# Score biases of five heads moved from VectorE to ScalarE and GpSimd, gate weights in two fp32r parts, and another written-out order, in a two-layer transformer kernel

## The chip, the cores and the metric

One Trainium2 chip. The kernel runs as one program on its 8 cores, with two of the 16 sequences on each core and no traffic between cores. The metric is device time in microseconds (us) of the slowest core.

## What is computed

Each sequence is a 256x128 tile of fp32 (T=256 rows, D=128). It goes through six blocks, each on the layer norm of x and added to x; norms, routing and softmax are in fp32:

```
x = x + 0.5 * ffn0(norm(x))      # 8 experts, top 2 by sigmoid score + bias, hidden 256, relu squared
x = x + attn0(norm(x))           # 16 heads of 8, rotary half, a null key, causal
x = x + 0.5 * ffn0(norm(x))
x = x + 0.5 * ffn1(norm(x))      # 8 experts, softmax over the top 2 gates, hidden 512, relu, biases b1, b2
x = x + attn1(norm(x))           # 16 heads of 8, causal, relative position bias per head on the scores
x = x + 0.5 * ffn1(norm(x))
```

All experts are computed for all rows; a row's gate weight is zero for the experts that it did not choose.

## The kernel before, in words

The two sequences of a core are two streams, s0 and s1, that share the engines. Each engine's work for a stream is a Python generator that stops (`yield`) at the places where the engine may turn to other work. `TURNS`, one string of digits for each engine, is the order written out by hand: digit 0 or 1 takes the next piece of stream 0 or 1, digits 2 and 3 the next piece of set-up work (`prepare`, `split_hi`, `split_lo`). Every engine is strictly in order, and between engines there are only semaphores, so each digit also decides what stands behind what. Stages are numbered n = 0 to 5; s0 runs about half a stage ahead of s1.

**Precision.** Products of the feed-forward layers are three fp32r matmuls (high x high, low x high, high x low), for up (L227 to L229, two hidden blocks of 128 for each step j) and for down (L251, L252, L257). The rounded part of the weights is made once by ScalarE (L969), the rest by VectorE for layer 0 and GpSimd for layer 1 (L976, L978). The rounded part of the hidden values is made by ScalarE (L333), the rest by GpSimd (L356) or VectorE (L394, L397).

**Gate weights.** TensorE makes the gate logits (L266), ScalarE the exponentials (L314, L318), VectorE the rest. In layer 0 VectorE counts for each expert how many others stand ahead of it: greater (L428), equal (L429) and with a lower number (L430), the sum of both (L432), a reduction over 8 columns (L433), and the weight where the count is below 2 (L434). In both layers the weight w is then split into `NPARTS` = 3 bf16 parts, each written three times (L442, and L445 for what is left), TensorE transposes these 72 columns (L274), ScalarE copies them to `wT` (L321), and TensorE multiplies `wT` by a 0/1 matrix `pick` (72x1024, bf16) to spread the weights of two experts over all partitions (L237, 64 matmuls in all); ScalarE copies that to `wb` (L304), and VectorE multiplies the up product by it (L379 in layer 0, L384 in layer 1). Nearly every one of these steps on VectorE waits for the one before it by a semaphore (`link`). The bias b2 of layer 1 goes in by one more matmul with `wT` (L260), for which `prepare` on VectorE splits b2 into three bf16 parts once (L1054 to L1062).

**Attention.** For each head TensorE makes scores twice. First queries by keys (L538, L539, `s1_full`), from which VectorE takes each row's maximum (L726, `maxima`; a one-column copy, L723, carries a wait for every second head). After 8 heads the maxima are put beside the queries (L736, L738), TensorE transposes these (L548) and ScalarE copies them (L630, `q2T`). Then keys by queries, with the maximum subtracted (L566, L567, `s2_full`). In layer 1 VectorE adds the bias table to these scores and writes them to `biased`, one of `NB` = 3 buffers (L790 with 256 columns, L791 with 128), and ScalarE takes the exponential (L646). TensorE multiplies by the values for four heads at a time (L510), ScalarE copies the sums (L597), TensorE turns them back (L578), VectorE divides (L801, L803), TensorE turns that (L583) and applies the output matrix (L588). The scores of a head are put in PSUM bank `BANK[h]`, and TensorE waits until the head before it in that bank has been read:

```
            pe.wait_ge(s.p_raw if f.null else s.s2_biased, earlier[-1])
...
            dve.wait_ge(s.s2_full, H * b + h + 1)
            if h >= NB:
                dve.wait_ge(s.p_raw, H * b + h - NB + 1)
```

**The first stage.** VectorE's first work is `pick`, the norm (L136, L140, L147) and the low parts of the first weights; TensorE turns the normed rows (L168), ScalarE copies them (L175).

## Time and profile before

| | |
|---|---|
| median of 3 runs | 313.53 us (313.18 to 313.73) |
| the profiled execution | 312.55 us, of which its slowest core spans 310.8 us |
| spans of the 8 cores | 307.2 to 310.8 us, granted TensorE clock 0.835 to 0.840 |
| TensorE matmuls | 264.6 us busy, 85% of the span, 1992 |
| TensorE weight loads | 224.2 us, 72% |
| VectorE | 233.3 us, 75%, 856 instructions |
| ScalarE | 192.4 us, 62%, 387 |
| GpSimd | 135.4 us, 44%, 182 |
| chain that ended last | TensorE 58%, VectorE 21%, ScalarE 6%, issue 5%, GpSimd 5% |

A share of busy time is a mean over stages that differ much: in the timeline both streams are in attention at about 61 to 106 us and again at 208 to 252 us, where the granted clock is mostly 0.50, and in feed-forward stages for most of the rest, where it is mostly 1.00. So a saving is read from the place where it is made.

### The profile page before, as it was taken

Reading aid. Unit: us, or ns where it says so; the run is one execution under the profiler, and the core shown is the slowest. Engines: PE = TensorE matmul, PEld = TensorE weight load, DVE = VectorE, ACT = ScalarE, POOL = GpSimd, SP = SyncE. Lnnn points to the kernel's source line nnn. Section 1 sums busy time; section 2 is a strip of 40 time slices with the busy share of each in tenths; the row PEclk is TensorE's granted clock in tenths of the full one; section 3 lists DMA queues with packets and bytes.
Section 4 is the critical chain, followed back from the end, with each engine's and each line's share of the span. In section 5 each row is a group of like instructions: output and inputs, shape, how many; then the busy total and the mean of one; then the engine's idle time right before and its main releaser. Section 6 shows DMA issues by size and latency. Waiting matters only on the chain.

```text
span 310.8 us, 5990 instructions; the slowest of 8 cores (307.2 to 310.8 us)
## 1 busy us (share of the span) xinstructions
PE 264.6 (85%) x1992; PEld 224.2 (72%) x1992; DVE 233.3 (75%) x856; ACT 192.4 (62%) x387; POOL 135.4 (44%) x182
## 2 busy tenths in 40 slices
PE   0389699668989889699999999978779789999995
PEld 0369488437756569588899999946656468999995
DVE  2799975589952488787999687866998847888572
ACT  1579489633646548486768678406528627587762
POOL 1024058860689706042555986431000104638653
PEclk9999779855557589989999999975555859999999
DMA  6999920000000000000499990000000000000000
GB/s 93 286 232 333 209 37 2 0 2 0 3 0 2 0 2 1 0 3 0 57 120 117 123 127 5 2 2 0 2 1 0 2 0 3 0 3 0 3 18 19
DMA packets 15688, 14.07 MB, mean 45 GB/s; under 512 B 1504, under 2 KB 13608, under 8 KB 15656
## 3 DMA queue, kind: packets, MB, share of 16 engines
q1 hardware_dynamic: 15656, 13.68, 25.4%
q8 instruction: 16, 0.26, 0.4%
q14 instruction: 16, 0.13, 0.1%
HBM read 12.36 MB, written 1.31 MB: 44 GB/s over the span
## 4 chain that ended last, share of the span: by engine, by line
PE 58%; DVE 21%; ACT 6%; issue 5%; POOL 5%; DMA 2%; SPq 0%; DVEq 0%; POOLq 0%; ACTq 0%
PE s_banks L227 6%; PE s_banks L257 6%; PE s_banks L228 6%; PE s_banks L229 6%; PE s_banks L251 5%; PE s_banks L252 5%; PE s_banks L510 5%; DVE s_junk L726 4%; PE s_banks L566 3%; PE s_banks L517 2%; DMA ffn_up_raw<-in_up 2%; PE s_banks L237 2%; PE s_banks L528 2%; PE s_banks L538 2%; DVE s_scaled L379 2%
## 5 line engine op out<-in xcount | busy, mean ns | idle before, releaser
L356 POOL TENSOR_TENSOR s_h_lo<-s_h,s_h_hi 128x512 fp32r<-128x512 f32 x56 | 73.7, 1327 | 69.2 <-ACT s_h L338 66.7
L333 ACT ACTIVATE s_h_hi<-s_scaled 128x512 fp32r<-128x512 f32 x96 | 59.7, 631 | 20.1 <-DVE s_scaled L384 14.8
L227 PE MATMUL s_banks<-s_x_hi,ffn_up_hi 128*128 128x256 f32 x192 | 61.0, 318 | 3.6 <-DVE s_scaled L384 1.3
L384 DVE SCALAR_TENSOR_TENSOR s_scaled<-s_banks,b,s_wb 128x256 f32<-128x256 f32 x128 | 54.2, 476 | 12.5 <-PE s_banks L229 8.3
L228 PE MATMUL s_banks<-s_x_lo,ffn_up_hi 128*128 128x256 f32 x192 | 56.1, 292 | 0.0
L229 PE MATMUL s_banks<-s_x_hi,ffn_up_lo 128*128 128x256 f32 x192 | 55.7, 290 | 0.0
L251 PE MATMUL s_banks<-s_h_hi,ffn_down_hi 128*128 128x256 f32 x192 | 50.5, 285 | 0.0
L252 PE MATMUL s_banks<-s_h_hi,ffn_down_lo 128*128 128x256 f32 x192 | 49.7, 282 | 0.0
L338 ACT ACTIVATE s_h<-s_scaled 128x512 f32<-128x512 f32 x76 | 47.1, 621 | 0.0
L227 PEld LDWEIGHTS s_banks<-s_x_hi,ffn_up_hi 128*128 128x128 f32 x192 | 39.0, 203 | 7.5 <-DVE s_scaled L384 3.0
L257 PE MATMUL s_banks<-s_h_lo,ffn_down_hi 128*128 128x256 f32 x192 | 40.2, 292 | 1.2 <-DVE s_h_lo L394 0.9
L228 PEld LDWEIGHTS s_banks<-s_x_lo,ffn_up_hi 128*128 128x128 f32 x192 | 38.9, 203 | 0.1
L229 PEld LDWEIGHTS s_banks<-s_x_hi,ffn_up_lo 128*128 128x128 f32 x192 | 38.7, 202 | 0.0
L251 PEld LDWEIGHTS s_banks<-s_h_hi,ffn_down_hi 128*128 128x128 f32 x192 | 36.3, 189 | 0.0
L252 PEld LDWEIGHTS s_banks<-s_h_hi,ffn_down_lo 128*128 128x128 f32 x192 | 36.3, 189 | 0.0
L159 POOL TENSOR_TENSOR s_vare<-s_mv,first 128x2 f32<-128x2 f32 x12 | 2.6, 215 | 76.7 <-DVE s_mv L140 76.3
L257 PEld LDWEIGHTS s_banks<-s_h_lo,ffn_down_hi 128*128 128x128 f32 x192 | 29.4, 189 | 3.1 <-DVE s_h_lo L394 1.2
L566 PE MATMUL s_banks<-s_q2T,s_kT 26*128 26x256 f32 x64 | 21.2, 521 | 3.3 <-ACT s_oT L597 2.3
L379 DVE SCALAR_TENSOR_TENSOR s_scaled<-s_banks,s_wb 128x512 f32<-128x512 f32 x32 | 21.4, 681 | 3.2 <-PE s_banks L229 1.8
L304 ACT COPY s_wb<-s_banks 128x512 f32<-128x512 f32 x32 | 18.6, 582 | 6.8 <-PE s_banks L237 6.6
L726 DVE CUSTOM_DVE_ANT_0 s_junk<-s_banks,mask,s_null_s 128x128 bf16<-128x128 f32 x64 | 22.8, 412 | 0.0
L510 PE MATMUL s_banks<-s_probs,s_v 128*32 128x256 f32 (+1 forms) x256 | 22.3, 503 | 0.0
(159 smaller groups left out, 533.4 us busy)
## 6 DMA issues: line engine op xcount, KB each, us to landing
ffn_up_raw<-in_up SPq DMA_DIRECT2D x4, 512.0 KB, 9.1
ffn_down_raw<-in_down SPq DMA_DIRECT2D x4, 512.0 KB, 10.1
table_k<-curves_dram SPq DMA_DIRECT2D x16, 128.0 KB, 7.9
table_q<-curves_dram SPq DMA_DIRECT2D x16, 128.0 KB, 9.9
ffn_up_raw<-in_up SPq DMA_DIRECT2D x4, 256.0 KB, 7.3
ffn_down_raw<-in_down SPq DMA_DIRECT2D x4, 256.0 KB, 7.2
curves_dram<-s_curves SPq DMA_DIRECT2D x4, 256.0 KB, 9.1
wqkv<-in_wqkv SPq DMA_DIRECT2D x2, 192.0 KB, 3.3
```

What stands on the lines that cost most here:

```text
L227: mm(u, f.up_hi[:, k, :], m.x_hi[:, :], start=True, stop=False)
L228: mm(u, f.up_hi[:, k, :], m.x_lo[:, :], start=False, stop=False)
L229: last = mm(u, f.up_lo[:, k, :], m.x_hi[:, :], start=False, stop=True)
L251: mm(y, f.down_hi[:, k, :], h, start=k == 0, stop=False)
L252: mm(y, f.down_lo[:, k, :], h, start=False, stop=False)
L257: q = mm(y, f.down_hi[:, k, :], h, start=False, stop=last and i == 1 and f.b2 is None)
L333: nc.scalar.activation(m.h_hi[:, j % NH, :], m.scaled[:, j % NS, :], rounded).then_inc(s.hi_full, 1)
L338: nc.scalar.activation(m.h[:, j % NH, :], m.scaled[:, j % NS, :], rounded).then_inc(s.h_full, 1)
L356: nc.gpsimd.tensor_tensor(m.h_lo[:, j % NH, :], m.h[:, j % NH, :], m.h_hi[:, j % NH, :].bitcast(fp32), ALU.subtract).then_inc(s.lo_pool, 1)
L384: i = v.scalar_tensor_tensor(out=m.scaled[:, j % NS, k * T:(k + 1) * T], in0=s.ps[:, j % NU, k * T:(k + 1) * T], scalar=f.b1[:, 2 * j + k: ...
L510: i = mm(o, w.v[:, t, h, :], w.probs[:, h // 2 % NPR, h % 2, lo:hi], start=t == 0, stop=t == 1)
L726: i = v.tensor_tensor_reduce(out=w.junk[:, h % NJ, lo:hi], in0=s.ps[:, h % 4, lo:hi], in1=f.bias_q(h, t), scale=1.0, scalar=least, op0=ALU ...
```

## The change

1. **Score bias of five heads** (`ROUTED` = 2, 4, 7, 10, 13 of attn1). ScalarE copies the head's scores from PSUM to `biased` two heads ahead of its exponentials (`copy_scores`, `ROUTE_LEAD` = 2), GpSimd adds the table there in two instructions, and VectorE leaves these heads out. TensorE's wait for the bank goes to ScalarE's copy. `NB` is 4 instead of 3.
2. **Gate weights in two fp32r parts**, each written five times (80 columns): one rounding copy and one subtraction in place of three copies and two subtractions. The transposes, `wT`, `pick` and b2 are fp32r instead of bf16; `pick` is 80x8 and is read with a broadcast, b2 is split into two parts, and `ident_bf` goes.
3. **Ties and ranks in one sum**: "equal" and "greater" lie side by side, and the reduction goes over 16 columns instead of adding the two first.
4. **All four TURNS strings are other ones.** Semaphores p_ready and null_exp are renamed from_pool and for_pool.

```diff
-NPARTS = 3
-WR = NPARTS * NPARTS * E
+NPARTS = 2
+WCOPIES = 5
+WR = WCOPIES * NPARTS * E
...
+ROUTED = (2, 4, 7, 10, 13)
+ROUTE_LEAD = 2
...
-NPR, NJ, NB = 4, 4, 3
+NPR, NJ, NB = 4, 4, 4
...
     "vector": (
-        "003333003333333021103030010003033200120021011010011111101111000111000011000110000000000011011111111111111111"
+        "030303033333333023101033020120003300010002100101111111110111010101000100100101000001000001011111111111111111"
...
-            last = mm(s.ps[:, 2, i * T:(i + 1) * T], g.pick[0:WR, 2 * two + i, :], m.wT[0:WR, :], start=True, stop=True)
+            last = mm(s.ps[:, 2, i * T:(i + 1) * T], g.pick[0:WR, 2 * two + i:2 * two + i + 1].broadcast_to([WR, P]), m.wT[0:WR, :], start=True, stop=True)
...
-        i = nc.tensor.transpose(s.ps[0:WR, 1, :].bitcast(bf16)[:, 512 + t * P:512 + (t + 1) * P], m.wparts_flat[:, t, :], g.ident_bf[:, :])
+        i = nc.tensor.transpose(s.ps[0:WR, 1, T + t * P:T + (t + 1) * P].bitcast(fp32r), m.wparts_flat[:, t, :], g.ident_r[:, :])
...
-        v.tensor_tensor(m.ahead[:, :, :, :], other, own, ALU.is_gt)
-        link(v.tensor_tensor(m.tied[:, :, :, :], other, own, ALU.is_equal))
-        link(v.tensor_tensor(m.tied[:, :, :, :].rearrange("p t a b -> p t (a b)"), m.tied[:, :, :, :].rearrange("p t a b -> p t (a b)"),
-                             g.lower[:, :].unsqueeze(1).broadcast_to([P, ST, E * E]), ALU.mult))
-        link(v.tensor_tensor(m.ahead[:, :, :, :], m.ahead[:, :, :, :], m.tied[:, :, :, :], ALU.add))
+        tied = m.ahead[:, :, :, E:2 * E]
+        link(v.tensor_tensor(tied, other, own, ALU.is_equal))
+        v.tensor_tensor(m.ahead[:, :, :, 0:E], other, own, ALU.is_gt)
+        link(v.tensor_tensor(tied, tied, g.lower[:, :].rearrange("p (a b) -> p a b", b=E).unsqueeze(1).broadcast_to([P, ST, E, E]), ALU.mult))
         link(v.tensor_reduce(m.rank[:, :, :], m.ahead[:, :, :, :], AX.X, ALU.add))
...
-    for a in range(NPARTS):
-        i = v.tensor_copy(m.wparts[:, :, :, a, :], m.w[:, :, :].unsqueeze(2).broadcast_to([P, ST, NPARTS, E]))
-        if a < NPARTS - 1:
-            link(i)
-            link(v.tensor_tensor(m.w[:, :, :], m.w[:, :, :], m.wparts[:, :, 0, a, :], ALU.subtract))
-    i.then_inc(s.w_ready, 1)
+    wide = m.w[:, :, :].unsqueeze(2).broadcast_to([P, ST, WCOPIES, E])
+    link(v.tensor_copy(m.wparts[:, :, :, 0, :], wide))
+    v.tensor_tensor(m.wparts[:, :, :, 1, :], wide, m.wparts[:, :, :, 0, :].bitcast(fp32), ALU.subtract).then_inc(s.w_ready, 1)
...
+def routed(h):
+
+    return sum(x <= h for x in ROUTED)
+
+
+def bank_read(s, h):
+
+    return (s.for_pool, 1 + routed(h)) if h in ROUTED else (s.s2_biased, h + 1 - routed(h))
+
+
+def biased_ready(s, h):
+
+    return (s.from_pool, PAIRS + routed(h)) if h in ROUTED else (s.s2_biased, h + 1 - routed(h))
...
+    def copy_scores(h):
+        act.wait_ge(s.s2_full, H * b + h + 1)
+        if h >= NB:
+            act.wait_ge(s.p_raw, H * b + h - NB + 1)
+        nc.scalar.copy(w.biased[:, h % NB, :], s.ps[:, BANK[h], 0:HC]).then_inc(s.for_pool, 1)
...
-            act.wait_ge(s.s2_biased, h + 1)
+            if h + ROUTE_LEAD in ROUTED:
+                copy_scores(h + ROUTE_LEAD)
+                yield
+            act.wait_ge(*biased_ready(s, h))
             src = w.biased[:, h % NB, :]
...
+    else:
+        for h in ROUTED:
+            yield
+            if h == ROUTED[0]:
+                pool.wait_ge(g.load_tables, 16 * 4 * P // COPIES)
+            pool.wait_ge(s.for_pool, 1 + routed(h))
+            at = w.biased[:, h % NB, :]
+            v.tensor_tensor(at[:, 0:T], at[:, 0:T], f.bias_k(h, T), ALU.add)
+            v.tensor_tensor(at[:, T:HC], at[:, T:HC], f.bias_k(h, P), ALU.add).then_inc(s.from_pool, 1)
...
         for h in range(H):
+            if h in ROUTED:
+                continue
             yield
             dve.wait_ge(s.s2_full, H * b + h + 1)
```

Three places of the order. First **VectorE in s1's first feed-forward stage** (n = 0), from the last steps of the ranks on; b_sum, b_part and b_rows are the splitting of b2. Before:

```order
L432 TENSOR_TENSOR s_ahead<-s_ahead,s_tied 128x128
L433 TENSOR_REDUCE s_rank<-s_ahead 128x16
L434 SCALAR_TENSOR_TENSOR s_w<-s_rank,s_glog 128x16
L442 CAST s_wparts<-s_w 128x6x8
L445 TENSOR_TENSOR s_w<-s_w,s_wparts 128x16
L442 CAST s_wparts<-s_w 128x6x8
L445 TENSOR_TENSOR s_w<-s_w,s_wparts 128x16
L442 CAST s_wparts<-s_w 128x6x8
L1049 TENSOR_SCALAR wqkv<-wqkv 128x128
L1050 TENSOR_SCALAR wqkv<-wqkv 128x128
L1051 TENSOR_SCALAR bqkv<-bqkv 128x128
L394 TENSOR_TENSOR s_h_lo<-s_h,s_h_hi 128x512
```

With the change:

```order
L436 TENSOR_TENSOR s_ahead<-s_ahead,first 128x16x8
L437 TENSOR_REDUCE s_rank<-s_ahead 128x16
L438 SCALAR_TENSOR_TENSOR s_w<-s_rank,s_glog 128x16
L446 CAST s_wparts<-s_w 128x10x8
L447 TENSOR_TENSOR s_wparts<-s_w,s_wparts 128x10x8
L399 TENSOR_TENSOR s_h_lo<-s_h,s_h_hi 128x512 x2
L1091 TENSOR_SCALAR b_sum<-b_rows 80x128
L1093 CAST b_part<-b_rows 80x128
L1095 SCALAR_TENSOR_TENSOR b_sum<-b_part,part_rows,b_sum 80x128
L1097 TENSOR_TENSOR b_rows<-b_rows,b_part 80x128
```

The sum of ties and ranks, one part of w and one of b2 are gone, the scaling of the attention weights (wqkv, bqkv) stands further up, and both pieces of `s_h_lo` for s0 stand ahead of b2 (before, the last one stood behind b2 and a `s_scaled`).

Second, **VectorE at the start**, from the first norm on. Before:

```order
L136 BN_STATS s_bn<-s_x 128x6 x2
L140 BN_AGGR s_mv<-s_bn 128x2 x2
L147 TENSOR_SCALAR s_xn<-s_x,s_mv 128x128 x2
L976 TENSOR_TENSOR ffn_up_lo<-ffn_up_raw,ffn_up_hi 128x256
L978 TENSOR_TENSOR ffn_up_lo<-ffn_up_raw,ffn_up_hi 128x256
L976 TENSOR_TENSOR ffn_down_lo<-ffn_down_raw,ffn_down_hi 128x256
L978 TENSOR_TENSOR ffn_down_lo<-ffn_down_raw,ffn_down_hi 128x256
L403 CAST s_x_hi<-s_xT 128x256
L404 TENSOR_TENSOR s_x_lo<-s_xT,s_x_hi 128x256
```

With the change:

```order
L141 BN_STATS s_bn<-s_x 128x6 x2
L145 BN_AGGR s_mv<-s_bn 128x2 x2
L1013 TENSOR_TENSOR ffn_up_lo<-ffn_up_raw,ffn_up_hi 128x256
L152 TENSOR_SCALAR s_xn<-s_x,s_mv 128x128 x2
L1015 TENSOR_TENSOR ffn_up_lo<-ffn_up_raw,ffn_up_hi 128x256
L408 CAST s_x_hi<-s_xT 128x256
L409 TENSOR_TENSOR s_x_lo<-s_xT,s_x_hi 128x256
L1013 TENSOR_TENSOR ffn_down_lo<-ffn_down_raw,ffn_down_hi 128x256
```

The normed rows `s_xn`, which came ahead of all low parts of weights, now stand behind the first half of one.

Third, **ScalarE in attn1** (n = 4), from the copy of s0's second half of `q2T` on. Before:

```order
L630 CAST s0_q2T<-s0_banks 128x512
L646 ACTIVATE s0_probs<-s0_biased_scores 128x384 x9
L630 CAST s1_q2T<-s1_banks 128x512
L646 ACTIVATE s0_probs<-s0_biased_scores 128x384 x3
L630 CAST s1_q2T<-s1_banks 128x512
L646 ACTIVATE s0_probs<-s0_biased_scores 128x384 x2
L597 COPY s0_oT<-s0_banks 128x512
L646 ACTIVATE s1_probs<-s1_biased_scores 128x384 x5
L646 ACTIVATE s0_probs<-s0_biased_scores 128x384 x2
L646 ACTIVATE s1_probs<-s1_biased_scores 128x384 x2
```

With the change:

```order
L653 CAST s0_q2T<-s0_banks 128x512
L620 COPY s0_biased_scores<-s0_banks 128x384
L672 ACTIVATE s0_probs<-s0_biased_scores 128x384 x2
L620 COPY s0_biased_scores<-s0_banks 128x384
L672 ACTIVATE s0_probs<-s0_biased_scores 128x384 x3
L620 COPY s0_biased_scores<-s0_banks 128x384
L672 ACTIVATE s0_probs<-s0_biased_scores 128x384 x3
L620 COPY s0_biased_scores<-s0_banks 128x384
L653 CAST s1_q2T<-s1_banks 128x512
L672 ACTIVATE s0_probs<-s0_biased_scores 128x384 x3
L620 COPY s0_biased_scores<-s0_banks 128x384
L672 ACTIVATE s0_probs<-s0_biased_scores 128x384
```

Each `biased_scores` copy is one routed head; it stands ahead of the exponentials of the head two before it. The copies of s1's `q2T` keep their place among the exponentials to within one.

## Rows read from the trace of the kernel before

**Rows 1.** windows of 10 us: window, length, busy of PE, PEld, DVE, ACT, POOL, clock, DMA
```profile
220.00:230.00 10.00, 9.18 (x68) 6.48 (x68) 9.97 (x62) 3.53 (x7) 0.00 (x0) 0.50 0.01 2
...
280.00:290.00 10.00, 10.00 (x87) 9.95 (x87) 7.84 (x17) 7.77 (x15) 7.92 (x7) 1.00 0.01 2
```

**Rows 2.** TensorE's timeline where it waits: start, length, work, [idle before <-releaser]
```profile
15.28 0.43 PE L274 MATMUL s_banks<-ident_bf,s_wparts 128*72 128x128 bf16 x2 [1.81 <-DVE s_wparts L442]
...
33.96 0.30 PE L274 MATMUL s_banks<-ident_bf,s_wparts 128*72 128x128 bf16 x2 [2.17 <-DVE s_wparts L442]
...
38.96 0.79 PE L257 MATMUL s_banks<-s_h_lo,ffn_down_hi 128*128 128x256 f32 x2 [0.92 <-DVE s_h_lo L394]
...
112.35 0.30 PE L274 MATMUL s_banks<-ident_bf,s_wparts 128*72 128x128 bf16 x2 [0.35 <-DVE s_wparts L442]
...
129.68 0.30 PE L274 MATMUL s_banks<-ident_bf,s_wparts 128*72 128x128 bf16 x2 [2.39 <-DVE s_wparts L442]
...
145.60 0.30 PE L274 MATMUL s_banks<-ident_bf,s_wparts 128*72 128x128 bf16 x2 [0.43 <-DVE s_wparts L442]
```

**Rows 3.** timeline of VectorE, s1's first gate weights and the splitting of b2
```profile
32.01 0.29 DVE L432 TENSOR_TENSOR s_ahead<-s_ahead,s_tied 128x128 f32<-128x128 f32 x1
32.33 0.28 DVE L433 TENSOR_REDUCE s_rank<-s_ahead 128x16 f32<-128x128 f32 x1
...
32.86 0.19 DVE L442 CAST s_wparts<-s_w 128x48 bf16<-128x48 f32 x1
33.08 0.17 DVE L445 TENSOR_TENSOR s_w<-s_w,s_wparts 128x16 f32<-128x16 f32 x1
...
35.80 0.22 DVE L1056 CAST b_part<-b_rows 72x128 bf16<-72x128 f32 x1
...
36.64 0.22 DVE L1056 CAST b_part<-b_rows 72x128 bf16<-72x128 f32 x1
...
37.62 0.68 DVE L379 SCALAR_TENSOR_TENSOR s_scaled<-s_banks,s_wb 128x512 f32<-128x512 f32 x1
```

**Rows 4.** timeline at the start, TensorE, VectorE and ScalarE
```profile
7.13 0.66 PE L168 MATMUL s_banks<-first,s_xn 128*128 128x128 f32 x2 [7.13 <-DVE s_xn L147]
...
9.42 0.37 ACT L175 COPY s_xT<-s_banks 128x256 f32<-128x256 f32 x1
...
9.89 0.42 DVE L978 TENSOR_TENSOR ffn_up_lo<-ffn_up_raw,ffn_up_hi 128x256 fp32r<-128x256 f32 x1
...
10.90 0.42 ACT L314 ACTIVATE s_gexp<-s_banks,s_rstd 128x8 f32<-128x8 f32 x2 [0.59 <-PE s_banks L266]
```

**Rows 5.** timeline of VectorE, two heads of score bias in attn1
```profile
234.01 0.41 DVE L790 TENSOR_TENSOR s_biased_scores<-s_banks,table_k 128x256 f32<-128x256 f32 x1
...
234.54 0.41 DVE L790 TENSOR_TENSOR s_biased_scores<-s_banks,table_k 128x256 f32<-128x256 f32 x1
```

**Rows 6.** TensorE's timeline in attn1, where it waits
```profile
218.80 0.47 PE L538 MATMUL s_banks<-s_kT,s_qT 24*128 24x128 f32 x1 [1.11 <-DVE s_top L726]
...
221.56 0.58 PE L566 MATMUL s_banks<-s_q2T,s_kT 26*128 26x256 f32 x1 [0.46 <-DVE s_biased_scores L791]
...
226.02 0.57 PE L566 MATMUL s_banks<-s_q2T,s_kT 26*128 26x256 f32 x1 [0.36 <-DVE s_biased_scores L791]
```

**Rows 7.** ScalarE's timeline in attn1
```profile
226.00 0.52 ACT L646 ACTIVATE s_probs<-s_biased_scores 128x384 f32<-128x384 f32 x1 [1.79 <-DVE s_biased_scores L791]
...
235.79 1.81 ACT L646 ACTIVATE s_probs<-s_biased_scores 128x384 f32<-128x384 f32 x4
```

**Rows 8.** groups of the page, GpSimd additions and TensorE weight loads: xcount | busy, mean ns
```profile
L356 POOL TENSOR_TENSOR s_h_lo<-s_h,s_h_hi 128x512 fp32r<-128x512 f32 x56 | 73.7, 1327 | 69.2 <-ACT s_h L338 66.7 <-PE s_banks L257 2.2
...
L686 POOL TENSOR_TENSOR s_x<-s_x,bo 128x256 f32<-128x256 f32 x2 | 1.5, 734 | 0.0
...
L237 PEld LDWEIGHTS s_banks<-s_wT,pick 72*128 72x128 bf16 x64 | 4.5, 105 | 4.8 <-ACT s_wb L304 2.3 <-ACT s_wT L321 1.3
...
L228 PEld LDWEIGHTS s_banks<-s_x_lo,ffn_up_hi 128*128 128x128 f32 x192 | 38.9, 203 | 0.1
```

More of the change, by code:

```diff
@@ L320, in ffn_act @@
     act.wait_ge(s.wT_psum, c + 1)
-    nc.scalar.copy(m.wT[0:WR, :], s.ps[0:WR, 1, :].bitcast(bf16)[:, 512:512 + T]).then_inc(s.wT_ready, 1)
+    nc.scalar.copy(m.wT[0:WR, :], s.ps[0:WR, 1, T:2 * T]).then_inc(s.wT_ready, 1)
     yield
@@ L503, in values @@
         if j == SETS // 2:
-            pe.wait_ge(s.p_raw if f.null else s.s2_biased, max(h for h in range(H) if BANK[h] == 1) + 1)
+            last = max(h for h in range(H) if BANK[h] == 1)
+            pe.wait_ge(*(s.p_raw, last + 1) if f.null else bank_read(s, last))
         for t, (lo, hi) in enumerate(((0, T), (T, HC))):
@@ L863, in ffn_layer @@
                          loaded=[sem(f"load_{name}_{n}") for n in range(2 * E * nb // (2 * nb))], chunk=2 * nb, **own)
-        f1 = ffn_layer(1, 4, 2, ctx, other_lo={}, gate=sb("gate1", [P, E]), b1=sb("b1", [P, 4 * E]), b2=sb("b2_split", [WR, D], bf16), scale=0.5 / E)
+        f1 = ffn_layer(1, 4, 2, ctx, other_lo={}, gate=sb("gate1", [P, E]), b1=sb("b1", [P, 4 * E]), b2=sb("b2_split", [WR, D], fp32r), scale=0.5 / E)
         mask = sb("mask", [P, T])
@@ L880, in program @@
         part_rows = sb("part_rows", [WR, NPARTS])
[L881 removed]
+        b2_rows, b2_part, b2_sum = sb("b2_rows", [WR, D]), sb("b2_part", [WR, D], fp32r), sb("b2_sum", [WR, D])
         def stream(number):
```

60 lines of the change are left out of this document (29 added, 31 removed).

## The prediction, as it was put on record

> **What bounds the kernel now.** I read the windows first, since a mean over the span hides that the stages differ. The reader is to see two kinds. In a feed-forward window TensorE is busy for all 10 us at clock 1.00, with 87 matmuls, 0.115 us each [rows 1]; there only TensorE's own instructions count. With both streams in attention VectorE is busy 9.97 of 10 us at clock 0.50, and TensorE 9.18 [rows 1]: two engines near their end, so work taken from one is worth only the slack of the other. Next I read TensorE's timeline for its idle time. Five of the eight transposes of gate weights (L274) are waited for, by VectorE's `wparts`: 1.81, 2.17, 0.35, 2.39 and 0.43 us [rows 2]. Such a wait is where the gate chain shows; before the other three TensorE has other work until the weights are there. Then VectorE's own timeline, to see how long each step of the gate chain takes [rows 3], and the two attention timelines [rows 5 to 7].
>
> **Gate chain, ties and parts.** The step of adding ties to "greater" goes: from 32.01 to 32.33, 0.32 us. The reduction now reads 256 columns where it read 128. An operation with 256 columns lasts 0.13 us longer than one with 128, which I estimate from 0.42 us against 0.29 us in the rows [rows 3, 4], so 0.19 us stay. Of the parts, one step of copy and subtraction before takes 0.22 us (32.86 to 33.08) [rows 3]; two subtractions and one copy leave the five, about 3 x 0.215 = 0.64 us, and the two that stay write 80 columns instead of 48 or 16, some 0.03 and 0.07 us more at the rate of those 0.13 us for 128 columns. That leaves 0.56 us. So a gate chain is shorter by 0.75 us in layer 0 and by 0.56 us in layer 1. It is worth as much as TensorE waits there [rows 2]:
> - s1's first stage (wait of 2.17 us): -0.75.
> - s0's third (0.35 us): the wait itself, -0.35.
> - s1's third (2.39 us): -0.75.
> - s0's first in layer 1 (0.43 us): -0.43.
> - the three without a wait: nothing; TensorE's queue covers them. If that queue got shorter, each could give 0.56 us more.
>
> **b2 in two parts.** One part takes 0.84 us of VectorE, 35.80 to 36.64 [rows 3]. It lies on the path: s1's first `s_scaled` stands right behind at 37.62, and the last `s_h_lo` of s0 behind that, for which TensorE waits 0.92 us at 38.96 [rows 2, 3]. In the new order both pieces of `s_h_lo` come before b2, so this wait should go as well, but s1's up products still wait for b2. I take -0.84 and keep 0 and -1.76 as ends.
>
> **The start.** s_xn now stands behind the first half of the first low part. That half ends at about 9.89, when the next one starts [rows 4]. Then come two subtractions of 128 columns (estimated at 0.5 us from the 0.42 us of 256 columns) and the transposes with 0.66 us, so ScalarE's copy of xT, before at 9.42, starts at 11.05 or so. From that copy to gexp there were 1.48 us (9.42 to 10.90) [rows 4]; gexp comes at 12.5 instead of 10.90. The gate chain gives 0.75 us back: +0.9. The smaller `pick` only helps work ahead of that half, whose rounded weights ScalarE brings later than that, so nothing for it. Ends: +1.65 where the chain gives nothing back, and -0.75 where something else (the weights' arrival) sets the stage's pace anyway.
>
> **Five heads of attn1.** VectorE's bias of a head takes 0.53 us (234.01 to 234.54) [rows 5]; ten heads of two streams are 5.3 us less on VectorE. Not all of it reaches the end. VectorE works without a gap that matters from s0's first bias to s1's last maximum, and of s0's routed heads, 2, 4 and 7 lie in the part of it where VectorE sets the pace and 10 shortly behind it. TensorE, needed for every head's scores in the same stretch, waits only 1.11 + 0.46 + 0.36 = 1.93 us [rows 6]. So the stretch can shrink by three heads, 1.6 us, just inside the slack of TensorE. Afterwards TensorE sets the pace, and s1's five heads give nothing. I take -1.6, with ends 0 and -5.3.
>
> **What takes the five heads over.** ScalarE: ten copies at the pace of its exponentials, 4 in 1.81 us, so 0.46 us each [rows 7], 4.6 us in all. It is idle for up to 1.79 us at a time, waiting for VectorE's bias [rows 7]; that idle time is the cover. If it goes, the 4.6 us are ScalarE's own and could show in full. GpSimd: two additions; 128x256 takes 0.73 us, and 128x512 takes 1.33 us [rows 8], so 2.3 ns for a column, and 128x128 some 0.44 us: 1.17 us a head, 11.7 us in all, with GpSimd busy 0.00 of the 10 us in the window [rows 1]. Queued behind the ten pairs is only s0's next variance, after a whole output projection; nothing. The added wait is that of the copy for the scores of head h+2: queued behind it on ScalarE is the exponential of head h, and TensorE's values wait for that. Costed at nothing here, and priced as a rival below.
>
> **fp32r instead of bf16 on TensorE.** 64 matmuls with `pick`, 16 transposes and 4 with b2 keep their number and their columns. A weight load of `pick` lasts 0.105 us in bf16, one of fp32r 0.203 us [rows 8]. But in the full window fp32r loads are busy for 9.95 us of 10 beside the matmuls, and these still come every 0.115 us [rows 1], so the longer load hides: 0. Its ends are 0 and 64 x 0.098 = +6.3 us, were every load exposed. The Trainium skill, on the page "TensorE: Matmul & The Clock Gate", section "Weight-path perf modes — Fast Weight Load (FWL) and DoubleRow", says that the fast load is on for 128 weights of a type that is not FP32, and measured at about twice the speed; the rows show that ratio (0.105 to 0.203 us), and by that rule alone the change gives it up and the sum would be 6.3 us worse.
>
> **The sum.** +0.9 - 0.75 - 0.84 - 0.35 - 0.75 - 0.43 - 1.6 = -3.8 us. On the profiled execution, 312.55 us, that is 308.7 us. That execution lies 1.0 us below the median of the three runs, 313.53 us, against which the change is told: 309.7 us. Nothing is booked for the many other moves of the order: work is the same, and both orders are written for their own program.
>
> **The rivals.**
> - *More comes back than the waits show.* If TensorE's and VectorE's slack in attn1 can be used in full (-5.3 instead of -1.6) the time is 306.0 us. For it: the new order was laid for it, with four buffers instead of three, and TensorE, which waited 2.39 us in s1's third stage, may also keep its higher clock. Against it: TensorE's 9.18 us of 10 in the same window [rows 1].
> - *Nothing comes through.* The gate chains' gain turns into a wait for ScalarE's copies of wT and wb, and TensorE sets the pace of attn1: 313.0 to 314.1 us. Against it: waits of 2.17 and 2.39 us end with `wparts` and nothing else [rows 2].
> - *Slower: ScalarE's queue in attn1.* A routed head's way is copy 0.46 + additions 1.17 = 1.63 us, against 0.53 us on VectorE. The lead of two heads covers 2 x 0.46 = 0.92 us of the 1.17 us if exponentials are ready without a gap [rows 7, 8]: 0.25 us a head are missing. And the copy can stand in front of a ready exponential until TensorE has made the scores two heads on, about one head's work more, some 0.35 us. With 0.6 us a head, ten heads cost 6.0 us, attn1 gains nothing, and 2.2 us of the rest stay: 313.5 + 3.8 = 317.3 us. From 0.28 us a head on it turns the sign. For it: the timeline has stretches of four exponentials without a gap; against it: before, ScalarE waits for VectorE for longer than that shortage [rows 7].
> - *Slower: exposed weight loads*, 309.7 + 6.3 = 316.0 us. Against it: the window of 87 matmuls [rows 1].
> - *Slower: the order costs at the start and elsewhere* what the chains give, the start at its worse end and another 3 us of new waits behind moved steps: about 314.5 us.
>
> **How the numbers follow.** The forecast as summed, 307.5 to 311.7 us: 0.50. More comes back: 0.17. Nothing comes through: 0.09, of which some ends just faster. ScalarE's queue: 0.13. Loads: 0.04. Order: 0.07. A measurement of this kernel tells some 0.2% (0.6 us) from no change. So faster by over 0.2%: 0.50 + 0.17 + 0.04 = 0.71. Within: 0.06. Slower: 0.23. The predicted time is that of the likeliest, 309.7 us. The range goes from the case in which more comes back with the wait at 38.96 gone too, 305.1 us, to the order's case, 314.5 us; outside lie ScalarE's queue, mostly, and the exposed loads. The likeliest case's own range is 307.5 to 311.7 us.
>
> **What would show it.** Right: TensorE's waits before its gate transposes near 1.4 us in s1's first stage and 1.6 us in s1's third; a longer one at the start; the first `s_scaled` of s1 behind a shorter b2; the stretch from s0's first bias to s1's last maximum shorter by about 1.6 us; VectorE still near full there; fp32r `pick` loads of 0.2 us and 87 matmuls in a full window; ScalarE waiting for GpSimd for less than 0.3 us a head. Wrong: exponentials of routed heads that wait for GpSimd for 0.3 us and more, or copies that wait for TensorE with exponentials ready behind them (ScalarE's queue); a full window with fewer than 87 matmuls (loads); no shorter wait before the transposes, or other waits of the same length right behind them (nothing); attn1 shorter by more than 2 us (more).

## The result, and the profile after

| | before | with the change |
|---|---|---|
| median, runs on one chip | 313.18 us (312.39 to 313.73, 5 runs) | 310.60 us (308.85 to 310.65, 5 runs) |
| ratio | | 0.9899, 95% interval 0.9866 to 0.9933: 3.2 us less (the medians lie 2.6 us apart) |
| profiled execution | 312.55 us, slowest core 310.8 us | 308.85 us, slowest core 307.1 us |
| spans of the 8 cores | 307.2 to 310.8 us | 299.3 to 307.1 us |
| VectorE, ScalarE, GpSimd busy | 233.3, 192.4, 135.4 us | 224.3, 195.4, 147.4 us |

The forecast was 309.7 us, 3.8 us less. What it did not see is in the last row but one: the cores have come apart. The cores' spans and clocks with the change:

```profile
core 0: 307.1 us, clock 0.831
core 1: 299.3 us, clock 0.863
```

In each of six executions the slowest core lies at 307 to 309 us and the fastest at 298 to 301, and these are other cores from one execution to the next. The mean over all cores and executions is 303.4 us; over the 22 executions of before that ran beside the first experiments it is 310.3. Executions in which a whole half of the chip ran slow (322 us and more) are left out throughout; three of the change's six, the profiled one among them, are kept although one half lies over 1% above the other there, as their slowest cores (307.1 to 308.9 us) are like those of the other three (307.6 to 308.9). So a core gains 6.9 us on average, and the slowest of eight, which is what is timed, 3.8 us.

Of the steps, TensorE's timeline on core 0 shows these waits (start, length, work, [idle before <-releaser]); they answer to [rows 2]:

```profile
15.38 0.44 PE L279 MATMUL s_banks<-ident_r,s_wparts 128*80 128x128 f32 x2 [1.86 <-DVE s_wparts L447]
...
34.88 0.32 PE L279 MATMUL s_banks<-ident_r,s_wparts 128*80 128x128 f32 x2 [1.32 <-DVE s_wparts L447]
...
117.87 0.57 PE L173 MATMUL s_banks<-first,s_xn 128*128 128x128 f32 x2 [1.84 <-DVE s_xn L152]
...
129.91 0.32 PE L279 MATMUL s_banks<-ident_r,s_wparts 128*80 128x128 f32 x2 [0.19 <-DVE s_wparts L447]
...
136.09 0.41 PE L173 MATMUL s_banks<-first,s_xn 128*128 128x128 f32 x2 [1.59 <-DVE s_xn L156]
```

The gate waits fell from 2.17 to 1.32 us and from 2.39 to 0.19 us; those of 0.35, 0.43 and 0.92 us are gone or 0.28 us. But two waits of 1.84 and 1.59 us for the normed rows (L173) stand where there were none. They belong to the new order: the kernel with the order alone, below, has 1.84 us on all eight cores and 1.59 or 1.60 us on seven.

The same program on two cores, windows of core 0 and then of core 4 (window, length, busy of PE, PEld, DVE, ACT, POOL, granted clock, DMA):

```profile
34.00:42.00 8.00, 6.59 (x32) 6.16 (x33) 7.22 (x25) 5.68 (x11) 0.88 (x2) 0.63 0.61 79
95.00:103.00 8.00, 8.00 (x61) 5.07 (x61) 2.95 (x11) 3.89 (x10) 5.77 (x17) 0.50 0.00 0
```

```profile
34.00:42.00 8.00, 5.56 (x39) 4.74 (x40) 7.69 (x24) 6.72 (x13) 1.72 (x3) 1.00 0.56 73
95.00:103.00 8.00, 6.42 (x74) 4.18 (x75) 3.82 (x13) 5.67 (x15) 6.90 (x19) 0.92 0.00 0
```

Behind the same wait of 1.32 us, core 0 goes down to the lower level (1.2 of 2.4 GHz) for most of the window and core 4 keeps the higher one; from s1's first gate transposes to s0's next normed rows it is 7.8 to 8.1 us on five cores and 6.3 to 6.4 on three. At the end of the first attention stage core 4 is at the higher level and does 74 matmuls in the time of core 0's 61. There the clock comes up between 94 and 98 us on six cores and only at 110 and 111 us on the two that end last (305.8 and 307.1 us); on these two it also falls again behind the wait of 1.84 us. Of the 6.7 us between core 0 and core 4, 2.7 us arise on the way from s1's normed rows to its output projection in that stage. In the profiled execution of before all cores take almost the same way: behind s0's first gate transposes no stage differs by more than 1.2 us between them.

VectorE in attn1, core 0: s0's first bias and s1's last maximum put in place, where a stretch ends with the second one's own end:

```profile
214.80 0.42 DVE L827 TENSOR_TENSOR s_biased_scores<-s_banks,table_k 128x256 f32<-128x256 f32 x1 [1.97 <-PE s_banks L584]
...
228.94 0.19 DVE L773 SCALAR_TENSOR_TENSOR s_q_stage<-s_top,s_q_stage 128x16 fp32r<-128x16 f32 x1
```

and the same two of before, core 5:

```profile
216.98 0.42 DVE L790 TENSOR_TENSOR s_biased_scores<-s_banks,table_k 128x256 f32<-128x256 f32 x1 [1.97 <-PE s_banks L567]
...
232.84 0.19 DVE L738 SCALAR_TENSOR_TENSOR s_q_stage<-s_top,s_q_stage 128x16 fp32r<-128x16 f32 x1
```

The stretch is 14.33 us where it was 16.05: 1.7 us less, against 1.6 forecast. ScalarE waits for GpSimd's sums at some routed heads, never for long; groups of the page for the exponentials (x32, last columns: idle before, and for whom) and the weight loads of `pick`, and a full window:

```profile
L672 ACT ACTIVATE s_probs<-s_biased_scores 128x384 f32<-128x384 f32 x32 | 15.5, 523 | 4.0 <-DVE s_biased_scores L828 2.2 <-POOL s_biased_scores L749 1.7
...
L242 PEld LDWEIGHTS s_banks<-s_wT,pick 80*128 80x128 f32 x64 | 11.7, 226 | 4.0 <-ACT s_wb L309 3.0 <-ACT s_wT L326 0.9
```

```profile
280.00:290.00 10.00, 10.00 (x88) 10.00 (x86) 7.42 (x17) 7.94 (x17) 8.59 (x7) 1.00 0.01 2
```

1.7 us of waiting for GpSimd over ten heads, 0.17 us a head; additions of 0.73 and 0.46 us in the same profile, beside 0.73 and 0.44 forecast; loads of 0.226 instead of 0.105 us, and still 88 matmuls in a full window.

### The profile page after: what moved, and what is told of

Its sections match the earlier page's. It is cut to its first block, busy times and chain, and to the rows that moved or that the text cites. A ratio compares the mean times of both kernels' runs of the same rounds, so it can differ in the third digit from the quotient of the medians.

```text
span 307.1 us, 5968 instructions; the slowest of 8 cores (299.3 to 307.1 us)
## 1 busy us (share of the span) xinstructions
PE 263.6 (86%) x1992; PEld 228.3 (74%) x1992; DVE 224.3 (73%) x804; ACT 195.4 (64%) x397; POOL 147.4 (48%) x202
## 4 chain that ended last, share of the span: by engine, by line
PE 68%; DVE 14%; ACT 9%; issue 4%; DMA 2%; POOL 2%; SPq 0%; DVEq 0%; ACTq 0%; POOLq 0%
PE s_banks L232 7%; PE s_banks L234 6%; PE s_banks L233 6%; PE s_banks L527 6%; PE s_banks L262 6%; PE s_banks L256 6%; PE s_banks L257 6%; PE s_banks L583 4%; PE s_banks L242 3%; PE s_banks L534 3%; DVE s_junk L761 2%; PE s_banks L545 2%; DMA ffn_up_raw<-in_up 2%; PE s_banks L555 2%; PE s_banks L595 2%
## 5 line engine op out<-in xcount | busy, mean ns | idle before, releaser
L361 POOL TENSOR_TENSOR s_h_lo<-s_h,s_h_hi 128x512 fp32r<-128x512 f32 x56 | 75.7, 1362 | 82.3 <-ACT s_h L343 78.9
L232 PE MATMUL s_banks<-s_x_hi,ffn_up_hi 128*128 128x256 f32 x192 | 59.2, 308 | 0.8 <-DVE s_scaled L384 0.6
L234 PE MATMUL s_banks<-s_x_hi,ffn_up_lo 128*128 128x256 f32 x192 | 56.4, 294 | 0.0
L257 PE MATMUL s_banks<-s_h_hi,ffn_down_lo 128*128 128x256 f32 x192 | 49.9, 281 | 0.0
L262 PE MATMUL s_banks<-s_h_lo,ffn_down_hi 128*128 128x256 f32 x192 | 39.2, 287 | 0.7 <-DVE s_h_lo L399 0.7
L309 ACT COPY s_wb<-s_banks 128x512 f32<-128x512 f32 x32 | 18.7, 583 | 8.3 <-PE s_banks L242 8.0
L672 ACT ACTIVATE s_probs<-s_banks 128x384 f32<-128x384 f32 x32 | 14.0, 491 | 8.7 <-PE s_banks L584 8.6
## 6 DMA issues: line engine op xcount, KB each, us to landing
ffn_up_raw<-in_up SPq DMA_DIRECT2D x4, 512.0 KB, 10.1
```

What stands on the lines that cost most here:

```text
L232: mm(u, f.up_hi[:, k, :], m.x_hi[:, :], start=True, stop=False)
L234: last = mm(u, f.up_lo[:, k, :], m.x_hi[:, :], start=False, stop=True)
L257: mm(y, f.down_lo[:, k, :], h, start=False, stop=False)
L262: q = mm(y, f.down_hi[:, k, :], h, start=False, stop=last and i == 1 and f.b2 is None)
L361: nc.gpsimd.tensor_tensor(m.h_lo[:, j % NH, :], m.h[:, j % NH, :], m.h_hi[:, j % NH, :].bitcast(fp32), ALU.subtract).then_inc(s.lo_pool, 1)
```

## The experiments

Each ran five rounds beside the kernel before. "Mean" is below the mean of all cores' spans over a kernel's executions, and "slowest" the mean of each execution's longest span. The time lies 1.7 us above the slowest span.

### Part by part: gates, routing, order

Three parts (gate edits with ties; routing; order) give eight kernels. In the old order the routed pieces are taken out of VectorE's string and put into ScalarE's and GpSimd's where the change has them; in the new order without routing it is the other way round.

**Gate edits alone, old order** (parts 2 and 3 of the change with all that hangs on these two constants; `TURNS` as before).

```diff
-NPARTS = 3
+NPARTS = 2
+WCOPIES = 5
```

> The kernel before with parts 2 and 3 of the change alone (two fp32r parts, five copies, ties and ranks in one sum), in the order of before. By the sum of the prediction: s1's first gate wait 2.17 -> about 1.4 us, b2 one part shorter (-0.84), s1's third wait 2.39 -> about 1.6, s0's third (0.35) and first of layer 1 (0.43) gone: -3.1 us, so about 310.1 us beside 313.2, with all eight cores alike. Rival 'nothing comes through': within 0.6 us of 313.2, with new waits for ScalarE's wT and wb. Rival 'clock': the cores of one run come apart by 3 us and more, as they do in the changed kernel (298 to 309 us), because in some cores the granted clock rises to 1.00 earlier behind attention; then the slowest core gives about -1 to -3 us and the fastest -6 or more.

Measured: 310.43 us, ratio 0.9889 (0.9853 to 0.9926), 3.5 us less. TensorE's waits for the transposes on core 7, old order:

```profile
14.91 0.43 PE L275 MATMUL s_banks<-ident_r,s_wparts 128*80 128x128 f32 x2 [1.05 <-DVE s_wparts L443]
...
33.35 0.32 PE L275 MATMUL s_banks<-ident_r,s_wparts 128*80 128x128 f32 x2 [1.37 <-DVE s_wparts L443]
...
127.74 0.32 PE L275 MATMUL s_banks<-ident_r,s_wparts 128*80 128x128 f32 x2 [1.60 <-DVE s_wparts L443]
```

1.81 became 1.05, 2.17 became 1.37, 2.39 became 1.60, the other two are gone: 0.76 to 0.80 us for a chain (forecast 0.75 in layer 0). The expectation left out s0's first chain; with it the prediction's own terms for this part are -3.9 us. The matmul that waited 0.92 us at 38.96 now waits here:

```profile
37.51 0.51 PE L258 MATMUL s_banks<-s_h_lo,ffn_down_hi 128*128 128x256 f32 x2 [0.74 <-DVE s_h_lo L395]
```

That is 4.16 us behind the gate transposes, where it was 5.00. Within one execution the cores lie 2.4 to 6.1 us apart (2.0 to 5.0 in the kernel before, 7.1 to 10.5 with the change), none below 303.5 us: the rival of the clock gets the 3 us that it asked for in some executions, but not its slowest core (-3.7 us instead of -1 to -3), and most of what sets the changed kernel's cores apart is not in this part. The whole change is worth no more than this part.

**Routing alone, old order.**

```diff
+ROUTED = (2, 4, 7, 10, 13)
...
-NPR, NJ, NB = 4, 4, 3
+NPR, NJ, NB = 4, 4, 4
```

> The kernel before with part 1 of the change alone (five heads over ScalarE and GpSimd, four buffers); the order of before, with the routed pieces taken out of VectorE's string and put into ScalarE's and GpSimd's. By the prediction's term: -1.6 us, so 311.6 us. By the trace of the changed kernel, where s1's stretch from its attention norm to its output projection is 3.1 us shorter on the slow cores: -2 to -3, about 310.7 us. By the rival of ScalarE's queue: +3 us or more. The cores stay alike (spread under 4 us) if the order of the first attention stage, which is not touched here, is what sets them apart.

Measured: 313.36 us, ratio 0.9991 (0.9973 to 1.0008). No gain that can be told (0.7 us in the mean of the cores), so both figures expected are wrong. VectorE's stretch got 1.1 us shorter (216.09 to 231.04 on core 1), but s1's, from its normed rows to its output projection, only 0.8 us (55.3 to 54.5).

**All edits, old order.** Beside the change:

```diff
     "tensor": (
-        "000000000000120010000000000000100001001010111111...
+        "000000000100002000000010100000000010100110111011...
```

> All three edits of the program, but the order of before (routed pieces taken out of VectorE's string, put into ScalarE's and GpSimd's at the same place as in the change). The difference to the changed kernel is the order alone. If the prediction's sum holds and the new order costs +0.9 us at the start and gives nothing else, this kernel takes 313.2 - 4.7 = 308.5 us, 1 to 2 us less than the changed one. If the new order is what makes TensorE's clock rise earlier on some cores, this one has all cores alike near 308 to 309 us, and none near 299.

Measured: 310.32 us, ratio 0.9894 (0.9867 to 0.9921). Not 308.5: in the old order routing adds nothing to the gate edits. s1's stretch from its normed rows to its output projection is 53.3 to 53.9 us on five cores and 56.0 to 56.1 on three (53.5 to 54.2 with gate edits alone); why on three it is longer stays open. No core is near 299 us, as expected of the old order, but they are not alike either (303.6 to 309.6 us).

**Gate edits undone in the change** (three bf16 parts again; routing and new order stay).

```diff
-NPARTS = 2
+NPARTS = 3
```

> The changed kernel with the gate weights, pick and b2 back in three bf16 parts and the ties added as before; routing and the new order stay. By the prediction's terms for gate chain and b2 (-3.1 us, of which the new order may already hide the waits of 0.35 and 0.43 and part of b2): 2 to 3 us slower than the changed kernel, 312.5 to 313.5 us. If fp32r pick loads had a price of their own (rival, up to 6.3 us), this kernel would be faster than the changed one. If a denser stretch of TensorE behind shorter gate waits is what lets the clock rise on some cores, fewer cores lie near 299 us here than in the changed kernel.

Measured: 312.51 us, ratio 0.9971 (0.9952 to 0.9991), as expected. The last stage, from s1's gate transposes to the end, takes 31.4 us with bf16 loads and 31.4 us with fp32r loads (the end is here, and in the table below, that of VectorE's last addition; the output's way out takes 2.3 us more): the longer loads cost nothing there, and the rival of exposed loads is out.

**Routing undone in the change.**

```diff
-            if h in ROUTED:
-                continue
```

> The changed kernel with routing undone: all 16 heads get their bias from VectorE, each routed head's piece put back beside its neighbour in VectorE's string and taken out of ScalarE's and GpSimd's. Gate weights and the new order stay. The mean over the cores was 310.3 us before, 305.7 with the gate edits alone, 309.6 with routing alone and 305.7 with all edits in the old order, 303.4 in the change. If routing is worth something only in the new order (its place in attn1 was laid for it), the mean is 305 us or more and s1's stretch from attention norm to output projection back at 54 to 55 us (52.2 and 51.1 in the change). If the new order alone gives the 2.3 us, the mean stays near 303.5 to 304. By the prediction's term it is 1.6 us slower than the change. The slowest core near 308 to 310 in all these cases.

Measured: 312.02 us, ratio 0.9944 (0.9916 to 0.9971), 1.4 us slower than the change by the medians. Mean 305.7, slowest 310.0. VectorE's stretch is back at 16.04 us on core 0 (210.23 to 226.27), s1's stretch from attention norm to output projection at 52.0 to 53.8 us, less than the 54 to 55 expected: the new order keeps part of its gain there without routing.

**The new order alone** (before's program, all four strings new).

```diff
     "tensor": (
-        "000000000100002000000010100000000010100110111011...
+        "000000000000120010000000000000100001001010111111...
```

> The kernel before with part 4 alone: the new order of all four engines, with the routed heads' pieces put back on VectorE; three bf16 parts. It completes the table of gates, routing and order: mean over the cores 310.3 (none), 305.7 (gates), 309.6 (routing), 305.7 (gates and routing), 305.7 (gates and order), 308.7 (routing and order), 303.4 (all). If order and routing only pay together, this kernel has a mean near 310 to 311 us and a slowest core as slow as before or 1 us slower; if the order pays by itself, 308.5 to 309. By the prediction's start term the slowest core is 0.9 us or more slower than before.

Measured: 315.39 us, ratio 1.0054 (1.0035 to 1.0074): slower by 1.7 us. Together:

| kernel | ratio to before | mean | slowest |
|---|---|---|---|
| before | 1 | 310.3 | 312.0 |
| gates | 0.9889 | 305.7 | 308.3 |
| routing | 0.9991 | 309.6 | 311.5 |
| gates, routing | 0.9894 | 305.7 | 308.4 |
| order | 1.0054 | 311.1 | 313.8 |
| order, routing | 0.9971 | 308.7 | 311.1 |
| order, gates | 0.9944 | 305.7 | 310.0 |
| all: the change | 0.9899 | 303.4 | 308.2 |

On the slowest core, gates are worth 2.9 to 3.8 us everywhere. The order costs 1.7 to 1.8 us while VectorE still has all heads, and routing gives 1.8 to 2.7 us in the new order and 0.5 or nothing in the old: routing pays only in the new order. Together the two give 1.6 us in the mean without and 2.3 us with the gate edits, but 0.9 and 0.1 us on the slowest core: beside the gate edits their gain does not reach it.

Where it lies (means over the cores of the profiled executions, us; marks are TensorE's instructions, but for the end):

| from, to | before | gates | order | order, gates | change | fastest kernel, below |
|---|---|---|---|---|---|---|
| start, s0's first gate transposes | 14.3 | 14.0 | 15.9 | 14.7 | 14.4 | 13.6 |
| to s1's | 18.6 | 18.7 | 20.1 | 19.5 | 19.4 | 19.7 |
| to s1's normed rows of attn0 | 24.5 | 23.1 | 23.6 | 23.8 | 23.7 | 22.6 |
| to s1's output projection | 56.2 | 56.7 | 55.6 | 55.5 | 54.7 | 53.6 |
| to s1's gate transposes, fourth stage | 48.9 | 47.7 | 49.9 | 47.0 | 46.7 | 46.2 |
| to s1's normed rows of attn1 | 42.8 | 42.9 | 42.2 | 42.2 | 42.2 | 42.2 |
| to s1's output projection | 55.3 | 54.0 | 53.6 | 53.1 | 51.7 | 51.9 |
| to the end | 46.5 | 46.4 | 47.9 | 47.3 | 47.3 | 47.3 |

In the first row the arrival of the weights plays a part, which differs from execution to execution. The order alone loses 1.5 us between the first two gate transposes, 1.0 ahead of the fourth stage's and 1.4 behind the last projection, and gains 1.7 us in attn1, where routing then gives another 1.4 us (beside the gate edits, 53.1 to 51.7). Behind the first row its losses and gains add up to 0.1 us.

### The start

```diff
-        "030303033333333023101033020120003300010002100101...
+        "003303033333333023101033020120003300010002100101...
```

> The changed kernel with one pair of pieces of VectorE's string exchanged: s_xn stands ahead of the first half of the first low part again, as before. By the prediction's start term: where the first weights land late (8 to 9.5 us, half of the cores) s_xn no longer waits for them and s0's first gate transposes come 1.0 to 1.6 us earlier, where they land early (5.5 us) nothing changes. So the slowest core, mostly a late one, gains about 1 us: 309.3 us beside 310.3 for the change; mean over the cores about 302.8. If something else sets the pace (x_lo, the rest of the low parts), no difference over 0.3 us.

Measured: 309.07 us, ratio 0.9862 (0.984 to 0.9885), 1.2 to 1.5 us less than the change; mean 303.4, not the 302.8 expected, slowest 307.3 against 308.2. The start of the change on core 7, where the first weights land late (ScalarE rounds them at 8.50), rows of ScalarE, VectorE and TensorE:

```profile
8.50 0.62 ACT L1006 CAST ffn_up_hi<-ffn_up_raw 128x512 fp32r<-128x512 f32 x1 [6.41 <-DMA ffn_up_raw<-in_up]
```

```profile
9.15 0.42 DVE L1013 TENSOR_TENSOR ffn_up_lo<-ffn_up_raw,ffn_up_hi 128x256 fp32r<-128x256 f32 x1 [3.85 <-ACT ffn_up_hi L1006]
9.49 0.48 DVE L152 TENSOR_SCALAR s_xn<-s_x,s_mv 128x128 f32<-128x128 f32 x2
```

VectorE stands still for 3.85 us with the norm ready behind it. From that rounding to s0's gate transposes it is 7.1 us (8.50 to 15.60); before it was 6.4 (8.90 to 15.28), and with the two pieces exchanged 5.3 us on four of five late cores. So where weights land late this placement costs 1.8 us, and the change is 0.7 us behind before. Where they are there at 5.2 to 6.7 us, the same distance is 7.1 to 8.6 us before, 7.1 to 8.4 with the change and 6.1 to 7.0 with the pieces exchanged: some cost too, but none beside before. In each of the profiled executions several of the eight cores are late ones, and others each time.

### TensorE's clock

Theory: behind waits like those of 1.32 and 1.84 us TensorE goes down a level on some cores and not on others, and at the end of attention it comes up early on some and late on others; this parts the cores. The experiments add matmuls (128x256, fp32r) that are issued where TensorE waits and write half a PSUM bank that nobody reads.

```diff
+def fill(nc, s, w, x, times):
+    for _ in range(times):
+        nc.tensor.matmul(s.ps[:, 3, T:2 * T], w, x, start=True, stop=True)
...
+    if n == 3:
+        fill(nc, s, g.ident_r[:, :], s.ffn.x_hi[:, :], 12)
...
+    if n == 0 and s.number == 1:
+        fill(nc, s, g.ident_r[:, :], m.x_hi[:, :], 10)
```

**First places** (10 ahead of the gate transposes of s1's first stage; 12 ahead of the normed rows of n = 3 in both streams).

> The changed kernel with 34 added matmuls (128x256, fp32r, their result is not used) where TensorE waits: 10 before the gate transposes of s1's first stage (wait 1.3 us), 12 each before the transposes of the normed rows of both streams' fourth stage (waits 1.84 and 1.59 us). They take no time that isn't idle now at clock 1.00. Theory 'clock': some cores fall to a clock of 0.50 behind these waits (35 to 42 us in five of eight cores, 117 to 119 us in two), others of the same program don't. With the waits filled none falls: the stretch from s1's first gate transposes to s0's next norm is 6.4 us on all cores instead of 8.1, the mean over the cores falls by 1 to 2 us to about 302, and the slowest by 1.5 to 3 us. Rival 'the waits have nothing to do with it': the same spread as the change, or a few tenths slower for the matmuls that push later work.

Measured: 310.60 us, ratio 0.9903 (0.9875 to 0.993), no gain; mean 305.0, slowest 308.5. Half of the theory held: the stretch behind the first filler is 6.3 to 6.4 us on all eight cores, clock 1.00 from 34 to 42 us. But I had misread two rows: the wait of 1.84 us at 117.87 is s1's third stage (n = 2), and there is no wait ahead of s1's fourth. There the fillers are pure load (20.4 us became 21.7), and the real wait stayed open.

**The same with s_xn ahead** (the two diffs together).

> Both of the last two edits: s_xn ahead again and the three waits filled. If the two add up, the slowest core is 2.5 to 4 us below the change, about 307 us for the whole, and the spread over the cores smaller. If the clock at the end of the first attention stage, which is not touched, decides by itself, the slowest core stays near 308 us and only the mean falls.

Measured: 309.28 us, ratio 0.9871 (0.9852 to 0.989). Slowest 307.4 as without fillers, mean 304.0.

**Right places** (10 as before, 14 and 12 ahead of the normed rows of s1's n = 2 and s0's n = 3; s_xn ahead).

```diff
+    if f:
+        fill(nc, s, g, f.up_hi[:, 0:2, :], {(2, 1): 14, (3, 0): 12}.get((n, s.number), 0))
     pe.wait_ge(s.xn_ready, n + 1)
```

> The changed kernel with s_xn ahead again and 36 added matmuls (128x256, fp32r, result not used) at the three waits that were really there: 10 before the gate transposes of s1's first stage, 14 before the normed rows of s1's third stage (wait 1.84), 12 before those of s0's fourth (1.59). The run with fillers before s1's fourth stage cost 1.3 us there (20.4 to 21.7), as no wait was left in that place; here that is gone. Theory 'clock by the waits': 6.4 us from s1's first gate transposes to s0's next norm on all cores, and no fall at 117 to 119 us; slowest core 1.5 to 3 us below the one with s_xn ahead alone (307.3 us mean of the slowest), so 306.5 to 307.5 us for the whole. Rival 'the end of the first attention stage decides': there the clock rises at 94 us in some cores and at 109 us in others, before any of these fillers, so the slowest stays within 0.7 us of 309.1.

Measured: 305.18 us, ratio 0.9728 (0.9711 to 0.9746), 3.9 us below the kernel with s_xn ahead alone (4.2 by the ratios): more than expected. Mean 301.7, slowest 303.6, cores 298.5 to 303.0 us in the profile. Behind the first two places the clock is 1.00 on all eight cores; unfilled it fell behind the wait of 1.84 us on two of eight in the change and on five of eight with s_xn ahead alone. Behind the wait of 1.59 us it had fallen on none in these two kernels, so nothing shows that the 12 there do anything.

**And 6 more behind s0's normed rows at the end of each attention stage.**

```diff
     i.then_inc(s.xT_psum, 1)
+    if f:
+        fill(nc, s, g, f.up_hi[:, 0:2, :], {(2, 0): 6, (5, 0): 6}.get((n, s.number), 0))
```

> The last kernel with 6 more added matmuls behind the transposes of s0's normed rows at the end of each attention stage (third and sixth stage), where TensorE then waits 1.1 to 1.3 us for ScalarE's oT. If the fall of the clock behind that wait is what parts the cores there (98 to 104 us at 1.00, then 0.50 again on some), s1's output projection follows s0's by 13.7 us on all cores instead of 13.7 to 16.4, mean over the cores 301 to 302 us, slowest 304 to 306. If what lies before that wait decides, no gain over the last kernel, and at a clock of 0.50 the six cost 0.2 to 0.6 us.

Measured: 303.16 us, ratio 0.9657 (0.9642 to 0.9672): the fastest of all, by the ratios 10.8 us below before and 7.6 below the change. Mean 299.8, slowest 301.6. s1's output projection follows s0's by 12.9 us on six cores and by 13.7 and 15.3 on two (13.6 to 15.8 in the change). Two windows of its core 0 at the end of the first attention stage:

```profile
95.00:103.00 8.00, 6.50 (x82) 4.53 (x81) 4.08 (x16) 5.22 (x14) 6.10 (x18) 1.00 0.00 0
103.00:111.00 8.00, 7.02 (x57) 6.14 (x54) 5.72 (x20) 4.49 (x9) 0.09 (x1) 1.00 0.01 2
```

**Fillers in the kernel before.**

```diff
+    fill(nc, s, g, m.x_hi[:, :], {(0, 1): 16, (2, 1): 18}.get((n, s.number), 0))
     pe.wait_ge(s.w_ready, c + 1)
```

> The kernel before, nothing of the change, with 34 added matmuls (128x256, fp32r, result not used): 16 ahead of the gate transposes of s1's first stage (wait 2.17 us) and 18 ahead of those of its third (2.39 us). No step gets shorter; only TensorE is busy where it waited. The gate edits alone gave 4.6 us in the mean over the cores and 3.7 on the slowest, against 3.1 us by the prediction's waits. Theory 'part of that is the clock that no longer falls behind these waits': here the clock of 30 to 50 and 130 to 140 us is 1.00 on all cores (0.71 to 0.94 and 0.83 before) and the mean falls by 1 to 3 us though no chain is shorter. Rival 'only the chains count': no gain, 313.3 us or slightly more.

Measured: 313.42 us, ratio 0.9993 (0.9976 to 1.0009); my theory falls here and the rival holds. The mean clock rose from 0.838 to 0.849, and at 130 to 140 us it is 1.00 on all cores, where it was 0.83 to 0.95, for 0.2 us in the mean. Ahead of s1's first gate transposes, TensorE's timeline on core 1:

```profile
32.44 1.99 PE L167 MATMUL s_banks<-s_x_hi,ident_r 128*128 128x256 f32 x16
34.79 0.30 PE L281 MATMUL s_banks<-ident_bf,s_wparts 128*72 128x128 bf16 x2 [0.36 <-DVE s_wparts L449]
...
39.79 0.38 PE L263 MATMUL s_banks<-s_h_lo,ffn_down_hi 128*128 128x256 f32 x1 [1.71 <-DVE s_h_lo L401]
```

The next wait, for the low part that stands behind b2 on VectorE, is 1.71 us, and the clock falls there, on seven cores of eight. VectorE sets the pace of this place in the old order; a faster TensorE only waits longer.

## Why the prediction came out, step by step

**The gate chain, -0.75 in s1's first stage: right.** 2.17 to 1.32 us (0.85), and 1.37 with gate edits alone (0.80); s0's first, 1.81 to 1.05 us with gate edits alone (0.76). The working's terms for the parts add up to 0.54 us and not 0.56; nothing hangs on it.

**b2 and the wait at 38.96, -0.84: right in size, not in the wait.** With gate edits alone the matmul that waits comes 0.84 us sooner behind the gate transposes (4.16 for 5.00), though its wait falls only from 0.92 to 0.74 us. The 0.28 us of the change is the order's work: with the order alone, and b2 in three parts, that wait is 0.29 or 0.30 us. From the gate transposes to s0's next normed rows it was 9.0 to 9.1 us on four cores and 10.1 to 10.2 on four; with gate edits alone it is 8.2 on all. On the first four that is the term; on the others 1.1 us more goes with the clock, 0.66 or 0.67 in this stretch before and 1.00 now, for which the forecast had nothing.

**The third stage and layer 1, -0.35, -0.75, -0.43: right for the chains** (0, 1.60 and 0 us with gate edits alone). In the new order the wait of 2.39 is even 0.19 us; but 1.84 and 1.59 us of new waits stand beside it, of which the forecast had nothing.

**The start, +0.9: right only where weights land late.** There the placement costs 1.5 us (7.1 us beside 5.6 with gate edits alone; forecast 1.65) and the chain gives 0.76 back: +0.7 us. On the other cores nothing is lost beside before. The slowest core of the profiled execution is a late one (8.29 us), but so are cores 4 and 7 (8.52 and 8.50), which end at 300.4 and 300.9 us: this is not what parts the cores.

**attn1, -1.6: right for the change.** VectorE's stretch is 1.7 us shorter, and in the new order beside the gate edits routing gives 1.4 us by the ratio and 1.8 on the slowest core. What the step did not see is that this hangs on the order: in the old one VectorE's stretch shrinks by 1.1 us only, and of that 0.3 us by the ratio reaches the time where routing stands alone, and nothing beside the gate edits.

**What takes the heads over, and the loads, nothing: right.** Waits for GpSimd 0.17 us a head, under the 0.3 named; full windows of 88 matmuls. (The rival of ScalarE's queue says that the sign turns at 0.28 us a head; its own sum gives 0.22. The measured 0.17 lies under both.) The prediction weighed the Trainium skill, page "TensorE: Matmul & The Clock Gate", section "Weight-path perf modes — Fast Weight Load (FWL) and DoubleRow": its ratio is there (0.226 to 0.105 us), the cost by that rule alone (6.3 us) is not, as the last stage takes 31.4 us either way.

**"Nothing is booked for the many other moves of the order": luck.** They are not nothing. Behind the first gate transposes the order alone loses 1.5, 1.0 and 1.4 us in three stretches and gains 0.9, 0.6, 0.6 and 1.7 in the others, 0.1 us in sum. Nothing in the prediction says why this should cancel. Of the 1.7 us that the order costs on the slowest core, the start, which was booked, is most: 1.5 us where weights land late, and exchanging its two pieces gives 1.2 us back by the ratio.

**That eight cores go alike: never written, and wrong.** All rows were read from one core, since before the cores lay within 3.6 us. Put gates, order and routing one after the other: the prediction's terms are -3.9, +1.65 and -1.6 us, the slowest core shows -3.7, +1.7 and -1.8, and the mean of the cores -4.6, 0 and -2.3. So the forecast fits the slowest core term by term, while in the mean a core got 3 us more: some are 9 to 12 us faster than before (298 to 301 against a mean of 310.3), and the slowest stayed where the gate edits alone had put it. The rival "more comes back" named a kept clock; it came, on some cores only. That the timed core is one that takes nothing of this was not forecast.

What stays open: why at the end of the first attention stage the clock comes up at 94 us on one core and at 111 on another with the same instructions. The Trainium skill, same page, section "What's actually happening", says that the block which watches activity runs free of the kernel's start. The runs agree in that the same core takes either way in different executions (core 0 spans 307.1 us in one and 298.4 in the next); a run that shifts the start by a set amount was not made.

## What to carry to other kernels

Time a change that moves several things part by part before summing it: here one part carried all of the timed gain; of the other two, one cost time alone, one gave next to nothing, and together they gave 2.3 us in the mean of the cores and 0.1 us on the slowest. Where a time is that of the slowest of several cores, look at every core's span and clock first; a gain that only some cores take is not in the metric. A wait of TensorE that borders on work where TensorE sets the pace can cost more than its length, through the clock behind it; once nothing shorter can be made, cheap matmuls in it can be worth more than the change, and where another engine sets the pace they are worth nothing.
